# Second attention of a two-layer transformer: the band mask under the score tiles, and the row maxima, done by other instructions

## The chip, the core and the metric

The kernel runs on one core of a Trainium2 chip. Its engines work side by side and meet only at semaphores: TensorE (PE in the rows; PEld is its weight load), VectorE (DVE), ScalarE (ACT), GpSimd (POOL) and SyncE (SP), which here issues the DMAs. The metric is the time of one execution on the device in microseconds, the median of several runs.

## The reference, cut to what matters

Eight sequences of 512 tokens with 256 channels go through two layers of attention, feed-forward and a normalisation after each. The change lies in the attention of the second layer, which looks only at keys within 32 places of the query:

```python
# x: (8, 512, 256); 16 query heads, 4 key heads, 16 channels a head, WINDOW = 64
xq, xk, xv = rope((x @ Wq).reshape(b, s, 16, 16)), rope((x @ Wk).reshape(b, s, 4, 16)), (x @ Wv).reshape(b, s, 4, 16)
scores = einsum('bqhd,bkhd->bhqk', xq, repeat(xk, 4)) / sqrt(16)
mask = abs(idx[:, None] - idx[None, :]) <= WINDOW // 2
attn = softmax(where(mask, scores, -inf))
x = layernorm(x + einsum('bhqk,bkhd->bqhd', attn, repeat(xv, 4)).reshape(b, s, 256) @ Wo)
```

The feed-forward behind it has a shared part and 16 routed experts, of which each token takes four. The experts are picked by a long row of small VectorE instructions.

## The kernel before

The program runs the first attention, the first feed-forward and then `layer1`, the whole second layer, in which attention and feed-forward of different sequences are interleaved. In the profiled execution `layer1` starts at about 1228 us.

The attention of `layer1` is cut into 16 units, two to a sequence (two of the four key heads each), and a unit into 16 beats. A beat has one score tile: two query heads against one block of 128 queries, with the keys of the block and 32 to either side, which is 160 keys for the first and the last block of a sequence and 192 for the other two. The two heads lie side by side in one PSUM bank of 320 or 384 columns. Queries and keys are split in a high and a low part, so that a head has 48 rows of the contraction; the two key heads of a unit use different halves of TensorE's rows.

The score tile (`beat` and `score` of TensorE, matmuls of line 2065) serves one end: VectorE adds the band, 0 inside and -1e37 outside, and takes the largest value of each row (line 1688: for each of the two heads one instruction that adds, writes the tile back and accumulates the maximum, and one that reads the accumulator). At the end of a unit the 32 maxima of each row are negated (`negate`), transposed (line 2096), and put by DMA as two more rows under the queries. The beats of the next unit then form the same scores once more in transposed form with those 50 rows (line 2054), three beats late (`T_BEHIND`), in the middle of the beat between the two score matmuls. ScalarE takes the exponential (line 1927), GpSimd cuts the band out of it by two selects (lines 1599 and 1604), and TensorE multiplies by the values (`attend`, line 2079, eight matmuls of 32 columns of the array for every two beats).

The PSUM banks for all of this are a ring of three: every use waits (`take`) until the engine that read the bank's last use has released it. For a score tile that is VectorE at the end of line 1688.

What stands between the beats is written out by hand in `program`, `attention` and `feed`, in one order for all engines. In units 0 to 3 there is no feed-forward yet; there its weights are split and stored (`prepare`). From unit 4 on each beat is followed by one group of the feed-forward (six matmuls of 512 columns for the gate, the up or the down product, lines 63 and 2184), behind every eighth beat by two. In units 4, 6, 8 and so on the first beats also hold the picking of the experts (`route`, lines 1768 to 1828 of VectorE), and the last normalisation of the sequence before (`norm_out`). Units 16 to 19 have feed-forward alone.

Before the first unit all engines wait until `set_up` has reached `SETS` and the weights are split.

Of the kernel before, what the change touches and what calls it, by code (L numbers as in the profile page):

```python
# [17 lines left out]
BF16 = mybir.dt.bfloat16  # L18
# [4 lines left out]
P = 128  # L23
# [13 lines left out]
class Phase:  # L37
# [5 lines left out]
    def sb(self, name, shape, dt=F32):  # L43
        return self.ctx.enter_context(self.nc.sbuf_tensor(f"{self.name}_{name}", shape, dt))
# [1061 lines left out]
def layer1(nc, x_in, weights, rope_q_in, rope_k_in, band_in, w_tiles, w_router, bias, lower, spread, ident_in,  # L1106
# [4 lines left out]
    with ctx:  # L1111
# [4 lines left out]
        rope_k = sb("rope_k", [P, S])  # L1116
        ident = sb("ident", [P, P])
        band = sb("band", [P, WINDOW])
        x_sb = sb("x", [P, NT, D])
        xt = sb("xt", [P, 2, KD, S], F32R)  # L1120
        rot = sb("rot", [P, 2, S])
# [307 lines left out]
            def output(self, m): pass  # L1429
            def norm_out(self, m, pair, w): pass  # L1430

        SETS = 8
        STACK = 6 * 16
        block = ctx.enter_context(nc.Block())

# [205 lines left out]
        def _(dve):  # L1641
            dve.wait_ge(w_split, 2)
            dve.tensor_tensor(w_hl[:, 1], w_raw, raw(w_hl[:, 0]), ALU.subtract).then_inc(w_split, 1)
            dve.wait_ge(set_up, 7)
            dve.tensor_tensor(router_hl[:, 1], router_sb[:], raw(router_hl[:, 0]), ALU.subtract).then_inc(set_up, 1)
            dve.wait_ge(set_up, SETS)

            class Vector(Stages):
# [29 lines left out]
                def beat(self, u, b, ws, t, wt):  # L1678
                    if u is None:
                        return  # L1680
                    c, i, r = score_tile(b)
                    lo, hi, off = window(i)
                    wide = hi - lo
                    filled(dve, ws)
                    for h in range(2):
                        tile = ps[:, ws % RING, h * wide:(h + 1) * wide]
                        at = 16 * c + 4 * (r + h) + i
                        ins = dve.tensor_tensor_reduce(out=tile, in0=tile, in1=band[:, off:off + wide], scale=1.0,  # L1688
                                                       scalar=-3.0e38, op0=ALU.add, op1=ALU.max,
                                                       accum_out=rowmax[:, u % 2, at:at + 1])  # L1690
                    ins.then_inc(free[ws % RING], 1)
                    self.w_s = ws

                def negate(self, u):
# [306 lines left out]
        def _(pe):  # L2001
# [7 lines left out]
            class Tensor(Stages):  # L2009
# [28 lines left out]
                def beat(self, u, b, ws, t, wt):  # L2038


                    if ws is not None:
                        if b == 0:
                            pe.wait_ge(q_in[u % 2], (u // 2 + 1) * STACK)
                            if u % 2 == 0:
                                pe.wait_ge(k_in[u // 2 % 2], (u // 4 + 1) * STACK)
                        s_bank = take(ws)
                        self.score(u, b, s_bank, 0)
                    if wt is not None:
                        unit, c, tb, r = weight_tile(t)
                        lo, hi, _ = window(tb)  # L2050
                        if t % BEATS == 0:
                            pe.wait_ge(mrow_in, (unit + 1) * 32)
                        on = rows(c, 3 * HD + 2)
                        ins = pe.matmul(take(wt)[:, 0:2 * (hi - lo)],  # L2054
                                        k_st[unit // 2 % 2][on, unit % 2, tb * P:(tb + 1) * P],
                                        q_st[unit % 3][on, r:r + 2, lo:hi], start=True, stop=True)
                        ins.then_inc(full, 1)
                    if ws is not None:
                        self.score(u, b, s_bank, 1).then_inc(full, 1)

                def score(self, u, b, bank, h):
# [2 lines left out]
                    on = rows(c, 3 * HD)  # L2064
                    return pe.matmul(bank[:, h * (hi - lo):(h + 1) * (hi - lo)],  # L2065
                                     q_st[u % 3][on, r + h, i * P:(i + 1) * P],
                                     k_st[u // 2 % 2][on, u % 2, lo:hi], start=True, stop=True)

                def attend(self, step):
                    v, tb = divmod(step, NT)  # L2070
# [230 lines left out]
```

## Time and profile before

| | us |
|---|---|
| median of 3 runs | 2314.55 |
| lowest and highest run | 2313.66 and 2320.45 |
| profiled execution, its own time | 2326.84 |
| its span, from the first to the last instruction | 2324.9 |
| PE busy in the span | 2035.8 |
| DVE busy in the span | 1199.4 |
| ACT busy in the span | 850.4 |
| POOL busy in the span | 563.7 |

The profile has a page on the whole execution, and the trace behind it can be asked by stretches of time (busy time of each engine and the clock that TensorE was granted, as a share of 2.4 GHz), by lines of the kernel, in order of time, and for the chain of waits: the work that ended last, followed back from the last instruction, at each step to what released it or to the instruction before it on its engine. A row on the chain took part in the end; other rows ran beside it. Ends of matmuls are modelled, so that their durations overlap; the pieces of the chain don't.

### The profile page before, as it was taken

The numbers are of one execution on the slowest core, as the hardware profiler recorded it, in microseconds if no ns is written. First come the engines' busy times: TensorE is split into PE (matmuls) and PEld (weight loads), VectorE is DVE, ScalarE is ACT, GpSimd is POOL, SyncE is SP. The second block draws the span as 40 slices with busy tenths as digits, with TensorE's granted clock in tenths as the row PEclk, the third lists the DMA queues.
The fourth block names the chain that finished last, engine by engine and source line by source line (L and its number), as shares of the span: only waits on it lengthen the run. The fifth ranks groups of instructions, "written<-read, shape, count | busy, mean of one in ns | idle before, by whom it ended". The sixth has DMA issues, their size and how long they took to land. (4 is left out here: it accounts for less than half of the span.)

```text
span 2324.9 us, 28593 instructions
## 1 busy us (share of the span) xinstructions
PE 2035.8 (88%) x10176; PEld 1432.8 (62%) x10176; DVE 1199.4 (52%) x3586; ACT 850.4 (37%) x1563; POOL 563.7 (24%) x653
## 2 busy tenths in 40 slices
PE   5999999999599999999992678888989898989877
PEld 3555555555377787777772446666666565756556
DVE  4556656655153433343422455665666656575553
ACT  1444444444254444444441232323223232323212
POOL 1112222122200000000001344443434343434322
PEclk7577778877799999999995657998989898989988
DMA  5443345432220000000003442423233332323222
GB/s 99 65 65 66 56 65 83 74 58 36 69 97 28 28 1 28 28 28 28 12 7 107 111 132 75 103 67 89 74 87 85 78 94 59 100 47 96 64 77 77
DMA packets 95070, 153.40 MB, mean 66 GB/s; under 512 B 10448, under 2 KB 53200, under 8 KB 94928
## 3 DMA queue, kind: packets, MB, share of 16 engines
q1 hardware_dynamic: 94928, 151.57, 27.7%
q8 instruction: 81, 1.33, 0.2%
q14 instruction: 61, 0.50, 0.1%
HBM read 90.71 MB, written 18.87 MB: 47 GB/s over the span
## 5 line engine op out<-in xcount | busy, mean ns | idle before, releaser
L1055 PE MATMUL f_ps<-f_h_hl,f_w 128*128 128x512 f32 x1152 | 298.2, 396 | 8.8 <-DVE f_h_hl L956 6.5
L956 DVE TENSOR_TENSOR f_h_hl<-f_h_f,f_h_hl 128x512 fp32r<-128x512 f32 x192 | 131.7, 691 | 325.2 <-ACT f_h_hl L996 325.2
L488 DVE CUSTOM_DVE_ANT_0 a_ps<-a_ps,a_causal 128x128 f32<-128x128 f32 (+3 forms) x512 | 235.1, 523 | 101.2 <-PE a_ps L637 101.0
L1688 DVE CUSTOM_DVE_ANT_0 l_ps<-l_ps,l_band 128x192 f32<-128x192 f32 (+1 forms) x512 | 164.5, 365 | 213.9 <-PE l_ps L2065 210.1
L1055 PEld LDWEIGHTS f_ps<-f_h_hl,f_w 128*128 128x128 f32 x1152 | 215.7, 188 | 63.9 <-DVE f_h_hl L956 9.7
L558 ACT ACTIVATE a_probs<-a_ps 128x384 f32<-128x384 f32 (+1 forms) x384 | 187.9, 526 | 153.4 <-PE a_ps L650 145.8
L994 ACT ACTIVATE f_h_f<-f_ps,f_b 128x512 f32<-128x512 f32 x192 | 132.2, 688 | 266.0 <-PE f_ps L63 264.8
L63 PE MATMUL l_ps<-l_fxt,l_gu_ring 128*128 128x512 f32 x768 | 209.5, 409 | 0.0
L2065 PE MATMUL l_ps<-l_k_st,l_q_st 48*128 48x192 f32 (+1 forms) x512 | 148.2, 349 | 61.7 <-DVE l_rowmax L1688 20.4
L63 PE MATMUL f_ps<-f_xm,f_w 128*128 128x512 f32 x768 | 200.5, 396 | 0.0
L1632 POOL TENSOR_TENSOR l_h_hl<-l_hidden,l_h_hl 128x512 fp32r<-128x512 f32 x96 | 123.3, 1285 | 294.9 <-ACT l_h_hl L1983 294.9
L434 POOL TENSOR_SCALAR_AFFINE_SELECT a_probs<-a_probs 128x512 f32<-128x512 f32 (+1 forms) x96 | 78.6, 819 | 471.1 <-ACT a_probs L558 471.1
L2065 PEld LDWEIGHTS l_ps<-l_k_st,l_q_st 48*128 48x128 f32 x512 | 98.9, 223 | 151.5 <-issue 94.9
L650 PE MATMUL a_ps<-a_q_st,a_k_st 50*128 50x128 f32 (+3 forms) x512 | 177.1, 426 | 16.9 <-ACT a_probs L558 16.7
L637 PE MATMUL a_ps<-a_k_st,a_q_st 48*128 48x128 f32 (+3 forms) x512 | 168.5, 433 | 25.9 <-DVE a_rowmax L488 13.4
L637 PEld LDWEIGHTS a_ps<-a_k_st,a_q_st 48*128 48x128 f32 x512 | 93.9, 228 | 136.6 <-DVE a_rowmax L488 79.8
L63 PE MATMUL l_ps<-l_fxt,l_gu_res 128*128 128x512 f32 x384 | 130.9, 488 | 51.2 <-DVE l_hidden L1846 48.9
L1927 ACT ACTIVATE l_probs<-l_ps 128x320 f32<-128x320 f32 (+1 forms) x256 | 117.5, 459 | 151.5 <-PE l_ps L2054 81.4
L63 PEld LDWEIGHTS l_ps<-l_fxt,l_gu_ring 128*128 128x128 f32 x768 | 144.3, 193 | 34.5 <-issue 4.7
L63 PEld LDWEIGHTS f_ps<-f_xm,f_w 128*128 128x128 f32 x768 | 143.8, 188 | 34.2
L1983 ACT ACTIVATE l_h_hl<-l_hidden 128x512 fp32r<-128x512 f32 x96 | 60.5, 630 | 259.6 <-DVE l_hidden L1865 241.9
L111 POOL TENSOR_SCALAR f_ln_var<-f_ln_mv 128x4 f32<-128x4 f32 x8 | 1.8, 230 | 585.3 <-DVE f_ln_mv L138 585.3
(207 smaller groups left out, 3477.8 us busy)
## 6 DMA issues: line engine op xcount, KB each, us to landing
l_gu_ring<-gu_scratch SPq DMA_DIRECT2D x64, 512.0 KB, 3.3
l_down_ring<-down_scratch SPq DMA_DIRECT2D x64, 256.0 KB, 3.3
a_q_st<-a_qk SPq DMA_DIRECT2D x96, 128.0 KB, 4.4
a_k_st<-a_qk SPq DMA_DIRECT2D x96, 128.0 KB, 6.8
l_q_st<-l_rot_hl SPq DMA_DIRECT2D x96, 128.0 KB, 4.4
l_x<-x SPq DMA_DIRECT2D x16, 512.0 KB, 4.0
f_stage<-in_f_w_dram SPq DMA_DIRECT2D x6, 1024.0 KB, 5.7
a_x<-in_x_dram SPq DMA_DIRECT2D x8, 512.0 KB, 4.0
```

The lines of the kernel that those rows point to most:

```text
L63: ins = pe.matmul(out, w[:, i, k, wcols], x[:, j, k, xcols], start=(n == 0), stop=(n == 3 * blocks - 1))
L488: ins = dve.tensor_tensor_reduce(out=tile, in0=tile, in1=causal[:, S - wide:S], scale=1.0, scalar=-3.0e38, op0=ALU.add, op1=ALU.max, accum ...
L558: act.activation(probs[:, at % 3, r, 0:wide], ps[:, 3 + k % 2, 0:wide], ACT.Exp, scale=HD ** -0.5).then_inc(t_free, 1)
L637: ins = pe.matmul(ps[:, k % 3, col:col + wide], q_st[st][on, h // 2, i * P:(i + 1) * P], k_st[st][on, h // 2, 0:wide], start=True, stop=True)
L650: ins = pe.matmul(ps[:, 3 + k % 2, col:col + width(tb)], k_st[st][on, h // 2, tb * P:(tb + 1) * P], q_st[st][on, h // 2, tb * P:S], start= ...
L956: dve.tensor_tensor(h_hl[:, r, 1, 0], h_f[:, r], raw(h_hl[:, r, 0, 0]), ALU.subtract)\
L994: act.activation(h_f[:, r], ps[:, j % 4], ACT.Relu, bias=b1_sb[:, j:j + 1]).then_inc(h_free, 1)
L1055: ins = pe.matmul(ps[:, 4 + k], w2_hl[:, a, j, k * P:(k + 1) * P], h_hl[:, r, b, 0], start=(j == 0 and i == 0), stop=(j == TILES0 - 1 and ...
L1632: pool.tensor_tensor(h_hl[:, r, 1], hidden[:, r], raw(h_hl[:, r, 0]), ALU.subtract).then_inc(h_lo, 1)
L1688: ins = dve.tensor_tensor_reduce(out=tile, in0=tile, in1=band[:, off:off + wide], scale=1.0, scalar=-3.0e38, op0=ALU.add, op1=ALU.max, acc ...
L1927: act.activation(probs[:, step % 3, r:r + 2, 0:hi - lo], ps[:, wt % RING, 0:2 * (hi - lo)].rearrange("p (h s) -> p h s", h=2), ACT.Exp, sc ...
L2065: return pe.matmul(bank[:, h * (hi - lo):(h + 1) * (hi - lo)], q_st[u % 3][on, r + h, i * P:(i + 1) * P], k_st[u // 2 % 2][on, u % 2, lo:h ...
```

## The change

For each score tile TensorE first multiplies the identity by the band, both in bfloat16, with the band once for each of the two heads. That is one matmul of 320 or 384 columns over all 128 rows, which fills the tile's bank with the mask. The two score matmuls then add to it. It stands at the head of the beat, behind the wait for the bank. VectorE takes the maxima of both heads by one `tensor_reduce` of the tile, which it no longer writes. Two casts at the start of the layer make the 16-bit identity and band; they stand in VectorE's set-up ahead of the last instruction that the other engines wait for, and `SETS` counts them.

```diff
+        band_b = sb("band_b", [P, 2, WINDOW], BF16)
+        ident_b = sb("ident_b", [P, P], BF16)
-        SETS = 8
+        SETS = 10
             dve.wait_ge(set_up, 7)
+            dve.tensor_copy(ident_b[:], ident[:]).then_inc(set_up, 1)
+            dve.tensor_copy(band_b[:], band[:].unsqueeze(1).broadcast_to([P, 2, WINDOW])).then_inc(set_up, 1)
             dve.tensor_tensor(router_hl[:, 1], router_sb[:], raw(router_hl[:, 0]), ALU.subtract).then_inc(set_up, 1)
...
                     filled(dve, ws)
-                    for h in range(2):
-                        tile = ps[:, ws % RING, h * wide:(h + 1) * wide]
-                        at = 16 * c + 4 * (r + h) + i
-                        ins = dve.tensor_tensor_reduce(out=tile, in0=tile, in1=band[:, off:off + wide], scale=1.0,
-                                                       scalar=-3.0e38, op0=ALU.add, op1=ALU.max,
-                                                       accum_out=rowmax[:, u % 2, at:at + 1])
-                    ins.then_inc(free[ws % RING], 1)
+                    out = rowmax[:, u % 2].rearrange("p (c r i) -> p c r i", c=2, i=NT)[:, c, r:r + 2, i]
+                    dve.tensor_reduce(out, ps[:, ws % RING, 0:2 * wide].rearrange("p (h s) -> p h s", h=2), AX.X, ALU.max)\
+                       .then_inc(free[ws % RING], 1)
...
                         s_bank = take(ws)
+                        lo, hi, off = window(score_tile(b)[1])
+                        pe.matmul(s_bank[:, 0:2 * (hi - lo)], ident_b[:], band_b[:, :, off:off + hi - lo], start=True,
+                                  stop=False)
                         self.score(u, b, s_bank, 0)
...
-                                     k_st[u // 2 % 2][on, u % 2, lo:hi], start=True, stop=True)
+                                     k_st[u // 2 % 2][on, u % 2, lo:hi], start=False, stop=(h == 1))
```

Nothing else is moved. On TensorE, in the beats of a unit with feed-forward (in the trace these run at about 1606 to 1611 us), a group of the feed-forward, a score tile and the next group stand like this before (the transposes of line 2017 belong to the next sequence's input):

```order
2041 L2184 MATMUL l_ps<-l_h_hl,l_down_ring 128x512 x6
2042 L2065 MATMUL l_ps<-l_k_st,l_q_st 128x192
2043 L2054 MATMUL l_ps<-l_q_st,l_k_st 128x320
2044 L2065 MATMUL l_ps<-l_k_st,l_q_st 128x192
2045 L63 MATMUL l_ps<-l_fxt,l_gu_ring 128x512 x6
```

The same place on TensorE after, where the lines have moved by three:

```order
2175 L2187 MATMUL l_ps<-l_h_hl,l_down_ring 128x512 x6
2176 L2048 MATMUL l_ps<-l_band_b,l_ident_b 128x384
2177 L2068 MATMUL l_ps<-l_k_st,l_q_st 128x192
2178 L2057 MATMUL l_ps<-l_q_st,l_k_st 128x320
2179 L2068 MATMUL l_ps<-l_k_st,l_q_st 128x192
2180 L63 MATMUL l_ps<-l_fxt,l_gu_ring 128x512 x6
```

The mask's matmul stands between the feed-forward's matmuls, which use all 128 rows as it does, and the score's, which use one half of the rows.

In the units without feed-forward score tiles stand close behind each other and behind `attend`. On TensorE in unit 1 before:

```order
1603 L2065 MATMUL l_ps<-l_k_st,l_q_st 128x160
1604 L2079 MATMUL l_ps<-l_probs,l_v_aug 32x160 x4
1605 L2065 MATMUL l_ps<-l_k_st,l_q_st 128x160
1606 L2054 MATMUL l_ps<-l_q_st,l_k_st 128x384
1607 L2065 MATMUL l_ps<-l_k_st,l_q_st 128x160 x2
1608 L2054 MATMUL l_ps<-l_q_st,l_k_st 128x384
```

And the same beats of unit 1 on TensorE after:

```order
1638 L2068 MATMUL l_ps<-l_k_st,l_q_st 128x160
1639 L2082 MATMUL l_ps<-l_probs,l_v_aug 32x160 x4
1640 L2048 MATMUL l_ps<-l_band_b,l_ident_b 128x320
1641 L2068 MATMUL l_ps<-l_k_st,l_q_st 128x160
1642 L2057 MATMUL l_ps<-l_q_st,l_k_st 128x384
1643 L2068 MATMUL l_ps<-l_k_st,l_q_st 128x160
1644 L2048 MATMUL l_ps<-l_band_b,l_ident_b 128x320
1645 L2068 MATMUL l_ps<-l_k_st,l_q_st 128x160
1646 L2057 MATMUL l_ps<-l_q_st,l_k_st 128x384
```

Here the mask's 128-row matmul comes between half-row matmuls that followed each other directly.

On VectorE, at the end of the picking of the experts in one sequence (about 1573 us in the trace), the rows read like this before:

```order
1910 L1776 TENSOR_REDUCE l_rank<-l_beats 128x64
1911 L1823 SCALAR_TENSOR_TENSOR l_chosen<-l_rank,l_score 128x64
1912 L1826 TENSOR_REDUCE l_total<-l_chosen 128x4
1913 L1828 TENSOR_SCALAR l_total<-l_total 128x4
1914 L1688 ISA l_ps,l_rowmax<-l_ps,l_band 128x160
1915 L1688 ISA l_rowmax 128x1
1916 L1688 ISA l_ps,l_rowmax<-l_ps,l_band 128x160
1917 L1688 ISA l_rowmax 128x1
1918 L1846 SCALAR_TENSOR_TENSOR l_hidden<-l_hidden,l_ps 128x512
```

And the same rows on VectorE after:

```order
1564 L1776 TENSOR_REDUCE l_rank<-l_beats 128x64
1565 L1823 SCALAR_TENSOR_TENSOR l_chosen<-l_rank,l_score 128x64
1566 L1826 TENSOR_REDUCE l_total<-l_chosen 128x4
1567 L1828 TENSOR_SCALAR l_total<-l_total 128x4
1568 L1690 TENSOR_REDUCE l_rowmax<-l_ps 128x2
1569 L1846 SCALAR_TENSOR_TENSOR l_hidden<-l_hidden,l_ps 128x512
```

Four instructions ahead of the feed-forward's gate product (line 1846) have become one, at the same place.

## Rows read from the trace of the kernel before

**Rows 1.** The page: PE busy; then the granted clock in 40 slices, tenths.

```profile
PE 2035.8 (88%) x10176; PEld 1432.8 (62%) x10176; DVE 1199.4 (52%) x3586; ACT 850.4 (37%) x1563; POOL 563.7 (24%) x653
...
PEclk7577778877799999999995657998989898989988
```

**Rows 2.** Stretches: start and end, length, busy time (and count) by engine, clock, DMA.

```profile
1273.00:1430.00 157.00, 118.23 (x557) 79.48 (x558) 79.24 (x327) 44.05 (x95) 65.39 (x76) 0.61 0.45 122
...
1545.00:1575.00 30.00, 20.72 (x117) 14.58 (x109) 26.83 (x74) 6.80 (x14) 10.40 (x12) 0.93 0.27 53
1575.00:1590.00 15.00, 15.00 (x56) 9.93 (x56) 5.38 (x24) 4.75 (x10) 4.96 (x6) 0.58 0.01 1
...
1430.00:2140.00 710.00, 640.54 (x3535) 454.93 (x3533) 444.75 (x1408) 215.13 (x439) 291.59 (x340) 0.92 0.30 80
2140.00:2325.00 185.00, 147.21 (x694) 109.22 (x693) 92.53 (x190) 45.56 (x87) 53.73 (x57) 0.88 0.22 71
```

**Rows 3.** The chain of waits by line, 1273 to 1430 us, share of that stretch.

```profile
by line: PE l_ps L63 23.2%; PE l_ps L2065 8.5%; PE l_ps L2079 6.7%; issue 5.5%; DMA l_q_st<-l_mrow 5.0%; POOL l_rot L1573 4.9%; PE l_ps L2054 3.8%; DMA l_q_st<-l_rot_hl 3.4%; POOL l_x L1626 3.1%; ACT l_probs L1927 2.9%; DVE l_rot L1661 2.7%
```

**Rows 4.** The chain of waits by line, 1430 to 2140 us, share of that stretch.

```profile
by line: PE l_ps L63 34.2%; PE l_ps L2184 11.8%; PE l_ps L2065 7.3%; PE l_ps L2079 4.8%; PE l_ps L2054 2.7%; issue 2.7%; PE l_ps L2166 2.0%; PE l_ps L2089 2.0%; DVE l_hidden L1846 1.9%; DVE l_ps L1688 1.9%; DVE l_beats L1770 1.9%; POOL l_ro
```

**Rows 5.** The chain in order of time at full clock: start, us, what.

```profile
1607.57 1.39 PE l_ps L2184 x6
1608.96 0.28 PE l_ps L2065
1609.24 0.06 PE l_ps L2054
1609.30 0.05 PE l_ps L2065
```

**Rows 6.** The chain behind the picking of the experts, at half clock.

```profile
1577.89 0.43 PE l_ps L2065
1578.32 0.35 PE l_ps L2054
1578.67 0.13 PE l_ps L2065
1578.80 2.86 PE l_ps L63 x6
...
1590.17 0.43 PE l_ps L2166
```

**Rows 7.** In order of time, PE: start, us, line, tiles, shape, [idle before, releaser].

```profile
1541.80 2.49 PE L63 MATMUL l_ps<-l_router_hl,l_fxt 128*128 128x16 f32 x21
...
1574.96 2.93 PE L63 MATMUL l_ps<-l_fxt,l_gu_res 128*128 128x512 f32 x6 [5.22 <-DVE l_hidden L1846]
```

**Rows 8.** In order of time, weight loads: ahead of a score tile, and at set-up.

```profile
1608.88 0.18 PEld L2065 LDWEIGHTS l_ps<-l_k_st,l_q_st 48*128 48x128 f32 x1 [0.36 <-issue]
...
1344.19 0.28 PEld L2065 LDWEIGHTS l_ps<-l_k_st,l_q_st 48*128 48x128 f32 x1 [0.60 <-ACT l_probs L1927]
...
1244.68 1.57 PEld L2017 LDWEIGHTS l_ps<-l_ident,l_x 128*128 128x128 f32 x8 [25.18 <-DVE l_router_hl L1645]
```

**Rows 9.** DVE in order of time: one score tile of 192 keys.

```profile
1609.44 0.36 DVE L1688 CUSTOM_DVE_ANT_0 l_ps<-l_ps,l_band 128x192 f32<-128x192 f32 x1
...
1610.03 0.14 DVE L1688 DVE_READ_ACCUMULATOR2_ANT l_rowmax<- 128x1 f32 x1
```

**Rows 10.** DVE by line and shape, 1430 to 2140 us: count, busy, mean ns, idle before.

```profile
L1688 DVE CUSTOM_DVE_ANT_0 l_ps<-l_ps,l_band 128x192 f32<-128x192 f32 x192 | 65.1, 382 | 92.9 <-PE l_ps L2065 92.9
L1688 DVE CUSTOM_DVE_ANT_0 l_ps<-l_ps,l_band 128x160 f32<-128x160 f32 x188 | 57.6, 348 | 79.7 <-PE l_ps L2065 79.0
...
L1776 DVE TENSOR_REDUCE l_rank<-l_beats 128x64 f32<-128x1024 f32 x6 | 7.3, 1220 | 0.2
...
L1826 DVE TENSOR_REDUCE l_total<-l_chosen 128x4 f32<-128x64 f32 x6 | 1.3, 220 | 0.2
```

**Rows 11.** Line 2065 from 1430 to 2140 us: why TensorE was idle before it.

```profile
  issue: 68.3, 167
```

## The prediction

> **What bounds the kernel now.** I read the page first: PE is busy for 88% of the span, and its granted clock is lower in places [rows 1]. As ends of matmuls are modelled, that share alone doesn't say that TensorE is the bound, so I went to the stretches. The change touches units 0 to 15 of `layer1` alone, 1273 to 2140 us, and these fall into three kinds [rows 2]. In units 0 to 3 (1273 to 1430) PE is busy for 118 of 157 us at a clock of 0.61, so it runs mostly at the lower of its two levels, 1.2 GHz. In the rest, 1430 to 2140, it is busy for 641 of 710 us at 0.92. Inside that lie stretches like 1545 to 1575, where the experts are picked and DVE is busy for 26.8 of 30 us; they occur six times, as the large reduction of the picking does [rows 10]. Behind each comes a stretch like 1575 to 1590, in which PE is busy throughout, at 0.58.
>
> The chain of waits then says what the end hangs on. From 1430 to 2140 TensorE's lines hold 65% of it by those listed, the score tile's line 2065 holds 7.3%, and the DVE line that the change shortens, 1688, holds 1.9% [rows 4]. In units 0 to 3 the four largest TensorE lines hold 42%, 2065 among them 8.5%; the rest are DMAs, GpSimd, ScalarE; 1688 is below the last one listed, 2.7% [rows 3]. So the change takes work from an engine that is seldom on the chain and gives some to the one that mostly is.
>
> **The change part by part.** *The added matmul, at full clock.* No matmul of 16-bit operands is in this trace, so it is bounded by neighbours. Six matmuls of 512 columns take 1.39 us on the chain, 0.232 each [rows 5]; 21 of 16 columns take 2.49 us, 0.119 each [rows 7]: a matmul with its own weight load costs at least that. For 320 and 384 columns in equal number, 352 on average, a straight line between the two gives 0.195 us, and the 512-column row alone in proportion gives 0.160. I take 0.160, from the row that is nearer in columns. From below it can be nothing: the score tile's first weight load finds PEld idle for 0.36 us [rows 8], and over 1430 to 2140 this kind of idle time before line 2065 is 68.3 us in 167 cases, 0.41 each [rows 11]; a matmul could fall into it. I don't count on that, because the row ahead of the score is a full-array group, and the mask's matmul joins that group; the gap should then stand behind the mask instead of ahead of it. From above, one matmul that overlaps with nothing takes 0.43 us on the chain (line 2166, 512 columns [rows 6]); I take 0.40.
>
> How many are on the path: 7.3% of 710 us are 51.8 us of line 2065 on the chain. A visit at full clock holds 0.28 + 0.05 us of it [rows 5], one at half clock 0.43 + 0.13 [rows 6]. Three visits at half clock follow each picking, so 18 in all, 10.1 us; the other 41.7 us at 0.33 to 0.36 are some 120 visits, together 138 of the 192 tiles. The others lie beside the picking, where DVE sets the pace and the matmul costs nothing; that cover goes if the picking gets shorter by more than the waits there, 5.22 us in the case shown [rows 7]. At half clock 512 columns take 2.86 / 6 = 0.48 us [rows 6], in proportion 0.33. So 120 x 0.160 + 18 x 0.33 = 19.2 + 5.9 = **25.1 us**, between 0 and 62.
>
> *The added matmul in units 0 to 3.* 8.5% of 157 us are 13.3 us of line 2065; at 0.56 to 0.60 a visit, 23 of 64 tiles are on the chain. Each pays 0.33 us at least. Here the mask stands among matmuls on half of the rows or on 32 columns (the two places in unit 1, above), so that a gap may be added: behind such a group the score's weight load was idle for 0.60 us and took 0.28 itself [rows 8]. The ends are 0 and 0.33 + 0.60; I take 0.45, near the lower price since ScalarE, not the array, is the releaser of that gap. 23 x 0.45 = **10.4 us**, between 0 and 21. A rule speaks against the change here: the Trainium skill, "TensorEngine Tiling (Array Packing)", section "Key Properties", says that changing the tiling mode drains TensorE. The trace agrees that the weight load waits at such a place (0.36 us [rows 8]) but not for how long a drain alone would be. With a whole 0.36 us for each of two more changes the price would be near 1 us a visit and this term 24 us in place of 10.
>
> *The shorter reduction.* A tile of 192 keys takes from 1609.44 to 1610.17, 0.73 us, by two adding instructions and two reads of the accumulator [rows 9]; one of 160 keys less by twice the difference of 382 and 348 ns, 0.66 us [rows 10]. A `tensor_reduce` of 1024 elements takes 1.220 us and one of 64 takes 0.220 [rows 10], 1.04 ns an element, so 384 take 0.55 us and 320 take 0.49. That these read SBUF and the new one reads PSUM I neglect; both adding instructions read PSUM and have the same price per element (34 ns for 32). A quarter is saved. On the chain 1688 has 13.5 us from 1430 to 2140 [rows 4] and at most 4.2 before [rows 3]; with the accumulator reads, listed apart, near 20. A quarter is **5 us**, and if only the listed part counts, 3.4. Off the chain each bank comes free some 0.18 us sooner, which TensorE mostly doesn't wait for. Over all 256 tiles the saving is 45 us at most, if DVE were the bound everywhere, against which speaks that DVE sat idle for 172 us before 1688 until line 2065 was done [rows 10].
>
> *The casts.* They stand in VectorE's set-up, ahead of the instruction for which PE's first weight load waited [rows 8]. 128 and 384 elements at 1.04 ns and some 0.15 us each make **0.7 us**, on the path. The wait that they share is not new.
>
> The sum is 25.1 + 10.4 - 5 + 0.7 = **+31.2 us**. The profiled execution took 2326.84 us (span 2324.9 and 1.9 around it), 0.5% above the median of the runs. It would be 2358.0; by the same ratio the median goes from 2314.55 to **2345**.
>
> **The rivals.** *TensorE gets the full clock more often: faster.* The mechanism is in the rows: the clock is at half where PE waited for others before (5.22 us of idle time, then six matmuls in 2.93 us [rows 7]) or does half-row work between waits (0.61 over units 0 to 3 [rows 2]). The mask is one more full-array matmul in each beat. Were the whole of it at full clock: in units 0 to 3, 78% of the time is at half clock (0.61 lies between 0.5 and 1), of 66 us of TensorE on the chain [rows 3] that are 52, and 26 would be saved; behind the pickings 84% of 15 us, 12.6, and half of that six times, 38 us. All 64 us would give 2326.84 + 31 - 64 = 2294, a median of 2282; it decides when half of it happens, 32 us, near 2314. For it speaks that PE has little idle time in these stretches; against it, that from 1575 to 1590 it was granted 0.58 although PE was busy throughout [rows 2], with full-array groups of 2.86 us in it [rows 6], beside which another 0.33 us a beat is little. The Trainium skill says in "TensorE: Matmul & The Clock Gate", Part 1, that the lower clock is the default and activity releases it; the rows agree in kind, and by that rule alone the sign of this term is a gain.
>
> *The matmul falls into the gap.* Then the term of 25.1 is gone, the one of 10.4 shrinks to a few us, and the sum is near 0: 2314. For it speaks the gap of 0.41 us before most score tiles; against it, that the same gap is needed between the array's modes afterwards.
>
> *The matmul overlaps with nothing.* At 0.40 us a visit at full clock and twice that at half, 48 + 14 + 20 - 4 = +78 us, a median of 2392. For it speaks that the score matmuls add to the same bank that it fills; against it, that groups of six that add to one bank run at 0.232 us a matmul.
>
> That the reduction saves nothing, a form of the change not doing what it says, would add the 5 us: 2350, inside the forecast's range.
>
> **How the numbers follow.** The forecast, with a part of a gain or loss of the clock, spans 2322 to 2370 and has 0.67. The clock at half or more of its worth has 0.15 (0.08 faster, 0.07 the same), the gap 0.08 (0.05 the same, 0.01 faster, 0.02 slower), full price 0.10. About 0.3% is what a measurement of this kernel can tell from no change, so the bounds are 2307.6 and 2321.5: faster 0.09, same 0.12, slower 0.79. For 8 in 10 the range reaches from 2316 to 2372, and leaves out the faster cases (0.09), some of those without change (0.04) and the full price (0.07).
>
> **What would show it.** In the profile after: the mask's matmul with 0.15 to 0.20 us of the chain per visit at full clock; the reduction at 0.49 and 0.55 us; the stretch without scores (2140 to the end) as long as before, 185 us; between two pickings some 4 us more than before; units 0 to 3 longer by about 10 us. I would be wrong if the granted clock of units 0 to 3 or of the stretch behind a picking rose well above 0.61 and 0.58, if the gap ahead of the score's weight load vanished as the mask's matmul appeared, or if DVE's line lay on the chain far more than 20 us.

## The result and the profile after

The changed kernel takes 2336.74 us in the median (20 runs, 2324.85 to 2359.56), the kernel before beside it 2314.53 us (20 runs). The ratio is 1.0092, with a 95% interval of 1.0067 to 1.0116: slower, by about 21 us. The forecast was 2345 us and slower. The profiled execution of after took 2359.56 us, the longest of the 20, so its differences to the profile of before are read by stretch and not as one sum.

The page of after, in the lines that answer to [rows 1] and to the groups of the change (columns as on the page of before):

```profile
PE 2091.2 (89%) x10432; PEld 1457.2 (62%) x10432; DVE 1162.5 (49%) x2820; ACT 855.9 (36%) x1563; POOL 562.3 (24%) x653
PEclk7587877876699999999995566998999898989998
PE 32%; DVE 8%; POOL 2%; issue 2%; ACT 2%; DMA 1%; SPq 1%; POOLq 0%; ACTq 0%; DVEq 0%
L2048 PE MATMUL l_ps<-l_band_b,l_ident_b 128*128 128x320 bf16 (+1 forms) x256 | 95.1, 372 | 53.4 <-DVE l_rowmax L1690 16.7
```

256 matmuls came to PE, and VectorE is busy for 37 us less. A matmul's own duration (372 ns) is modelled and overlaps with its neighbours; what it costs is on the chain. At full clock, one beat (start, us, what):

```profile
1922.26 0.18 PE l_ps L2048
1922.44 0.28 PE l_ps L2068
1922.72 0.06 PE l_ps L2057
1922.78 0.05 PE l_ps L2068
```

and at half clock, behind a picking:

```profile
1609.35 0.29 PE l_ps L2048
1609.64 0.43 PE l_ps L2068
1610.07 0.35 PE l_ps L2057
1610.42 0.13 PE l_ps L2068
```

The mask is 0.18 us at full clock and 0.29 at half, and the three pieces behind it are those of before to 0.01 us [rows 5, 6]. The gap that before had ahead of the score tile [rows 8] did not take the mask in. The weight loads of the same beat (idle time before them in brackets):

```profile
1922.10 0.10 PEld L2048 LDWEIGHTS l_ps<-l_band_b,l_ident_b 128*128 128x128 bf16 x1 [0.28 <-issue]
1922.37 0.18 PEld L2068 LDWEIGHTS l_ps<-l_k_st,l_q_st 48*128 48x128 f32 x1 [0.17 <-issue]
```

VectorE by line and shape, 1430 to 2140 us (count, busy, mean ns, idle before), and the first weight load of the layer:

```profile
L1690 DVE TENSOR_REDUCE l_rowmax<-l_ps 128x2 f32<-128x384 f32 x95 | 52.9, 557 | 102.1 <-PE l_ps L2068 101.2
L1690 DVE TENSOR_REDUCE l_rowmax<-l_ps 128x2 f32<-128x320 f32 x93 | 45.7, 491 | 95.7 <-PE l_ps L2068 95.7
```

```profile
1255.53 1.56 PEld L2017 LDWEIGHTS l_ps<-l_ident,l_x 128*128 128x128 f32 x8 [25.74 <-DVE l_router_hl L1649]
```

The reductions take 0.49 and 0.56 us, from PSUM, and PE's first load waits 0.56 us longer than before [rows 8].

**Where the time went.** Three stretches of after: units 0 to 3 (from the split of the attention's weights to the transpose of unit 3's negated maxima), unit 4 up to its picking, and the four periods from the second picking to the sixth (start and end, length, busy by engine, clock, DMA):

```profile
1252.80:1447.70 194.90, 149.21 (x656) 94.42 (x657) 75.54 (x138) 45.52 (x98) 69.62 (x80) 0.60 0.40 107
1447.70:1483.10 35.40, 33.12 (x152) 23.47 (x151) 19.73 (x38) 7.68 (x16) 9.70 (x11) 0.74 0.07 13
1603.40:2095.10 491.70, 449.39 (x2544) 316.88 (x2544) 286.52 (x578) 150.57 (x300) 199.63 (x232) 0.94 0.30 80
```

The first and the third of these in before:

```profile
1242.40:1425.80 183.40, 125.27 (x591) 85.80 (x592) 84.83 (x331) 45.36 (x97) 69.80 (x79) 0.60 0.43 113
1571.90:2063.50 491.60, 444.32 (x2416) 316.27 (x2416) 305.35 (x961) 147.03 (x300) 200.25 (x232) 0.90 0.31 80
```

Units 0 to 3 are 11.5 us longer. The four periods are as long as before, 491.7 and 491.6 us, though the mask is on the chain there. The chain by line from 1603.4 to 2095.1 us in after:

```profile
by line: PE l_ps L63 33.6%; PE l_ps L2187 11.0%; PE l_ps L2068 7.2%; PE l_ps L2082 4.5%; PE l_ps L2048 3.8%; issue 2.7%; PE l_ps L2057 2.7%; PE l_ps L2169 2.1%; POOL l_rot L1575 2.1%; PE l_ps L2092 2.0%; DVE l_beats L1770 1.8%; DVE l_rowmax
```

3.8% of 491.7 are 18.7 us, 4.7 in a period. What balances them is the last column but two: the granted clock rose from 0.90 to 0.94. Length times clock is the length that the stretch would have at full clock if all of it hung on TensorE. It is 491.6 x 0.90 = 442 us before and 491.7 x 0.94 = 462 after: 20 us more for TensorE, and no later end.

10.4 us of the two profiles' difference of 32.9 lie ahead of `layer1`, in the first attention and feed-forward, which the change doesn't touch; over all profiles here that part takes 1233 to 1253 us. The 6.6 us in unit 4 (28.8 us before) came and went: a second profile of after has 29.6 us there, and e10 below, which changes nothing on TensorE, has 34.1.

**Time is product over clock.** Each run comes with its span and its mean granted clock. For the kernel before the product of the two hardly varies: four visits gave means of 1995.3, 1995.4, 1994.6 and 1995.9 us, with a standard deviation of 2.4 to 3.8 from run to run, while the spans vary by 10 us and more. So most of a run's chance, and much of what follows, is the clock. I use the product as a measure of TensorE's work, in us at full clock. It would be the kernel's time at full clock only if every stretch hung on TensorE, which units 0 to 3 do not. One execution of e3 (4336 us) and two of the kernel before beside e10 (2341 us each) stand far from the others and are left out of the ratios, clocks and products. For all kernels (clock: mean over the runs, in brackets the kernel before on the same chip; after was timed without spans of before, whose clock is worked out from its median, 1995.3 / 2312.6):

```
kernel                              ratio   interval           clock            product   against 1995.3
after                               1.0092  1.0067 to 1.0116   0.868  (0.863)   2028.8    +33.5
e1   mask, maxima as before         1.0080  1.0051 to 1.0109   0.865  (0.858)   2028.4    +33.1
e2   one reduction, no mask         0.9929  0.9896 to 0.9962   0.863  (0.858)   1994.3     -1.0
e10  the same without the casts     0.9939  0.9904 to 0.9974   0.866  (0.861)   1994.8     -0.5
e8   two reductions, no mask        0.9982  0.9954 to 1.0010   0.860  (0.858)   1995.7     +0.4
e3   the change from unit 4 on      1.0014  0.9988 to 1.0040   0.868  (0.858)   2021.8    +26.5
e4   the change in units 0 to 3     1.0062  1.0037 to 1.0087   0.854  (0.858)   1998.8     +3.5
e5   mask twice                     1.0232  1.0192 to 1.0273   0.870  (0.860)   2064.2    +68.9
e7   mask in 32 bits                1.0112  1.0066 to 1.0158   0.863  (0.858)   2028.1    +32.8
e6   32 columns on all rows         1.0065  1.0034 to 1.0096   0.855  (0.860)   1996.3     +1.0
e9   32 columns on half rows        1.0158  1.0127 to 1.0189   0.849  (0.858)   2003.3     +8.0
```

### The profile page after: what moved, and what is told of

Its sections match the earlier page's. It is cut to its first block and busy times, and to the rows that moved or that the text cites. A ratio compares the mean times of both kernels' runs of the same rounds, so it can differ in the third digit from the quotient of the medians.

```text
span 2357.8 us, 28339 instructions
## 1 busy us (share of the span) xinstructions
PE 2091.2 (89%) x10432; PEld 1457.2 (62%) x10432; DVE 1162.5 (49%) x2820; ACT 855.9 (36%) x1563; POOL 562.3 (24%) x653
## 5 line engine op out<-in xcount | busy, mean ns | idle before, releaser
L1690 DVE TENSOR_REDUCE l_rowmax<-l_ps 128x2 f32<-128x320 f32 (+1 forms) x256 | 133.8, 524 | 256.6 <-PE l_ps L2068 253.1
L2048 PE MATMUL l_ps<-l_band_b,l_ident_b 128*128 128x320 bf16 (+1 forms) x256 | 95.1, 372 | 53.4 <-DVE l_rowmax L1690 16.7
```

The lines of the kernel that those rows point to most:

```text
L1690: dve.tensor_reduce(out, ps[:, ws % RING, 0:2 * wide].rearrange("p (h s) -> p h s", h=2), AX.X, ALU.max)\
L2048: pe.matmul(s_bank[:, 0:2 * (hi - lo)], ident_b[:], band_b[:, :, off:off + hi - lo], start=True, stop=False)
```

## The experiments

**e1 and e2: each part alone.** e1 keeps the mask's matmul and takes the maxima as before (the band is added twice):

```diff
-                    dve.tensor_reduce(out, ps[:, ws % RING, 0:2 * wide].rearrange("p (h s) -> p h s", h=2), AX.X, ALU.max)\
...
+                    for h in range(2):
...
+                        ins = dve.tensor_tensor_reduce(out=tile, in0=tile, in1=band[:, off:off + wide], scale=1.0,
...
```

> The mask's matmul is added as in the changed kernel, but VectorE takes the maxima by the instructions of before (it adds the band a second time, which changes no maximum that counts). The array-path theory: each matmul costs its piece of the chain, the reduction gave back about 5 us, so this is 5 us slower than the changed kernel, near 1.012 of the kernel before. The rival, that the shorter reduction hides much of the matmul's cost: 15 to 20 us slower than the changed kernel, 1.016 to 1.018.

e2 keeps the single reduction, and nothing lays the band under the tile:

```diff
-                        pe.matmul(s_bank[:, 0:2 * (hi - lo)], ident_b[:], band_b[:, :, off:off + hi - lo], start=True,
-                                  stop=False)
```

> No mask at all: no added matmul, and one reduction of both heads over all keys of the tile, masked or not. The band is left out of the maxima; any upper bound of the row will do for them, so the softmax stays the same. Array-path theory: the reduction alone is worth about 5 us, 0.998 of the kernel before. The rival, that VectorE's shorter reduction is worth much more: 15 to 25 us, 0.989 to 0.994.

e1 came out at 1.008, below what either expectation had for it, and level with after: on top of the mask the shorter reduction gives nothing that these times can show. Their intervals reach 0.003 to either side, 7 us, so that the times alone don't tell nothing from the 5 us forecast; the products below do. e2 came out at 0.993: without the mask it gives 16 us. The four periods in e1:

```profile
1590.70:2082.13 491.43, 443.61 (x2544) 313.43 (x2544) 304.46 (x960) 150.15 (x300) 199.59 (x232) 0.94 0.31 80
```

and in e2:

```profile
1581.92:2053.41 471.49, 424.30 (x2416) 302.96 (x2416) 284.25 (x577) 146.81 (x300) 199.83 (x232) 0.95 0.32 84
```

Either part alone raises the clock from 0.90 to about 0.94, and both together get no more than that. Without the mask the rise shortens four periods by 20 us; with it, it pays for the mask. The products of the table agree: the mask is +33 us with the old maxima and +34.5 with the new ones (after against e2), the reduction -1 without the mask and nothing with it. So VectorE's saving takes nothing off the product; its gain comes with a higher granted clock.

**e3 and e4: the change in one part of the units.** One condition on the unit's number is put around both halves of the change, from unit 4 on in e3 and below it in e4:

```diff
+                    if u >= 4:
...
                         dve.tensor_reduce(out, ps[:, ws % RING, 0:2 * wide].rearrange("p (h s) -> p h s", h=2), AX.X, ALU.max)\
...
+                        if u >= 4:
                             pe.matmul(s_bank[:, 0:2 * (hi - lo)], ident_b[:], band_b[:, :, off:off + hi - lo], start=True,
```

> The change in units 4 to 15 alone; units 0 to 3 as before. Array-path theory: 25 us for the matmuls less 4 for the reduction, 1.009 of the kernel before, which is nearly all of the change's cost. The rival, that TensorE's clock comes back sooner behind the pickings and returns the matmuls' time: at most 7 us, 1.003 or less.

> The change in units 0 to 3 alone; units 4 to 15 as before. Array-path theory: 10 us, 1.004 to 1.005. The rival of the clock, by which the cost stays in the first units and in the one behind them: 11 to 18 us, 1.005 to 1.008.

e3 is level with before, as the rival of the clock had it, although its product is 26.5 us up: the clock, 0.868 against 0.858, gives it nearly all back. e4 is slower by 0.6% with a product of only +3.5: its units 0 to 3 are as long as in after,

```profile
1244.66:1439.01 194.35, 149.57 (x655) 94.77 (x656) 75.80 (x141) 45.48 (x98) 69.61 (x80) 0.60 0.40 107
```

11 us more at a clock of 0.60, where a microsecond of product costs 1.7 us, and no clock comes back. So most of the loss that the whole change is left with is that of units 0 to 3.

**e5: the mask twice.** A second copy of the matmul adds the band again; the products show whether a price is right when the clock hides it.

```diff
+                        pe.matmul(s_bank[:, 0:2 * (hi - lo)], ident_b[:], band_b[:, :, off:off + hi - lo], start=False,
+                                  stop=False)
```

> The changed kernel with the mask's matmul made twice for each tile (the band is added twice, which changes no maximum). Theory of the clock: between two pickings the first matmul of a tile was paid for by half-clock stretches that it removed; few are left to remove, so the second one costs its piece of the chain, 4 to 5 us a period of 123 us, and 14 to 18 us in units 0 to 4: 1.024 to 1.028 of the kernel before. The rival, that TensorE has room for such matmuls there (they fill gaps): the period stays near 123 us and only units 0 to 4 pay: 1.015 to 1.018.

1.0232 lies between the two expectations, close under the first. The product rose by 68.9 us, twice 33.5 and 2 more: the price is additive. The clock rose with the first matmul only (0.868 and 0.870 over the run), so that most of the second is paid, 1.4% of the 1.7% by which the product rises over that of after. The four periods are now 14 us longer:

```profile
1597.69:2103.07 505.38, 462.80 (x2672) 316.31 (x2672) 286.53 (x577) 153.47 (x300) 199.75 (x232) 0.95 0.30 78
```

**e6 and e9: is it the columns, or the change of mode?** Both are the kernel before with one more matmul of 32 columns ahead of each score tile, which overwrites its result. In e6 it is the identity on all 128 rows:

```diff
+                        pe.matmul(s_bank[:, 0:32], ident_b[:], band_b[:, 0, 0:32], start=True, stop=True)
```

> The kernel before with one matmul of 32 columns of the identity by the band at the place of the mask's, whose result the score overwrites; VectorE as before. Theory of the clock: a short matmul gives TensorE's array little work, so the half-clock stretches between two pickings stay (granted clock near 0.90 over the period) and it costs 0.10 to 0.12 us at each of the 23 visits on the chain: the period is 125 to 126 us, the whole 1.007 to 1.010 of the kernel before. The rival, that the mask's matmul fell into the gap ahead of the score's weight load: the period stays at 123 us and the whole is 1.000 to 1.004.

In e9 it uses the score's own queries, keys and half of the rows:

```diff
+                        pe.matmul(s_bank[:, 0:32], q_st[u % 3][rows(c, 3 * HD), r, i * P:(i + 1) * P],
+                                  k_st[u // 2 % 2][rows(c, 3 * HD), u % 2, 0:32], start=True, stop=True)
```

> The kernel before, and ahead of each score tile a matmul of 32 columns on the score's own half of the rows (the same queries by the tile's keys), whose result the score overwrites. It adds one matmul with its weight load and no change of the array's mode. The same with the identity on all 128 rows was at 1.0065. If what is dear is the change of mode ahead of the score tile (in units 0 to 3 above all), this run is at 1.000 to 1.003, and units 0 to 3 are longer by under 4 us. Rival: a matmul with its weight load costs at least 0.12 us wherever it stands, mode or not; then this run is at 1.005 to 1.009 as well, and units 0 to 3 are longer by some 8 us.

One beat at full clock on the chain, in e6:

```profile
1731.72 0.03 PE l_ps L2051
1731.75 0.28 PE l_ps L2070
1732.04 0.06 PE l_ps L2059
1732.10 0.05 PE l_ps L2070
```

and in e9, where the first piece of a group of half-row matmuls carries its gap:

```profile
1738.47 0.21 PE l_ps L2052
1738.68 0.16 PE l_ps L2061
1738.84 0.12 PE l_ps L2072 x2
```

Before has 0.39 us for such a beat [rows 5], e6 0.42, e9 0.49. On all rows 32 columns cost 0.03 us and 384 cost 0.18, so 352 columns are 0.15, 0.43 ns each; hardly anything is left for a fixed part. On the score's own half rows, with no change of mode, 32 columns cost 0.10. So the change of mode is not what is dear: the matmul that stays in the score's mode is the dearer one. Why it is dearer is not shown; its weights are also wider (a load of 0.18 us in e9, 0.10 in e6). The Trainium skill, "TensorEngine Tiling (Array Packing)", "Key Properties", has a drain at each change of mode; no run here shows a price for it on the chain, where the score tile's first piece is 0.28 us with a matmul on all rows ahead of it [rows 5] and with the added ones of after and e6.

Both expectations for e9 fall, for it lies above them; e6 lies between its two, and is slower although its product is up by 1.0 us only. Over the whole run the clock goes the other way here: 0.855 against 0.860 in e6, 0.849 against 0.858 in e9, the lowest of all. In e9's units 0 to 3, which are 6.8 us longer than in before, it was 0.57 (0.60 and 0.58 in the two profiles of before):

```profile
1252.24:1442.42 190.18, 140.01 (x656) 100.99 (x657) 86.00 (x333) 45.52 (x97) 70.00 (x80) 0.57 0.41 109
```

The four periods tell another story. In e6 and in e9:

```profile
1573.14:2057.52 484.38, 438.48 (x2544) 321.70 (x2544) 304.46 (x961) 147.47 (x300) 199.59 (x232) 0.92 0.31 82
1592.59:2087.26 494.67, 450.49 (x2544) 326.13 (x2544) 304.44 (x961) 148.93 (x300) 200.02 (x232) 0.92 0.30 80
```

Both have 0.92 there, above the 0.90 of before, and e6's periods are 7 us shorter than those of before, where one expectation had them longer and the other as long. So in this stretch the clock is higher with the short matmuls as well, by less than with the wide ones, and the mean over the run is lost elsewhere; where e6 loses its 15 us is not shown, since its profiled execution (2324.10 us) is 13.6 us under its median. The Trainium skill, "TensorE: Matmul & The Clock Gate", Part 1, says that activity releases the clock; the four periods fit that, the means over the whole run of e6 and e9 don't.

**e7: the mask in 32 bits.** Identity and band are cast to fp32r in place of bfloat16.

```diff
-        band_b = sb("band_b", [P, 2, WINDOW], BF16)
-        ident_b = sb("ident_b", [P, P], BF16)
+        band_b = sb("band_b", [P, 2, WINDOW], F32R)
+        ident_b = sb("ident_b", [P, P], F32R)
```

> The changed kernel with the mask's two operands in fp32r, 32 bits wide, in place of bfloat16; everything else as in the changed kernel. If a matmul on the chain is paid for by its columns alone, as the straight line of the prediction has it, nothing changes: 1.007 to 1.011 of the kernel before. Rival: 16 bits are part of the price, because the weight load of the mask takes 0.10 us in 16 bits and 0.18 us where a score tile's is 32 bits wide, and in units 0 to 3 this load is not hidden. Then some 0.08 us on up to 64 visits there and on part of 138 behind them: 1.011 to 1.016.

1.0112 lies where the two expectations meet, and its interval covers both. The product, 0.7 us below that of after, speaks for the first: the columns are the price, and no price of the mask's width shows.

**e8 and e10: whose gain is the reduction's?** e8 takes the maxima by one reduction a head, without the band and without the mask:

```diff
...
+                        ins = dve.tensor_reduce(rowmax[:, u % 2, at:at + 1], ps[:, ws % RING, h * wide:(h + 1) * wide], AX.X, ALU.max)
```

> No mask's matmul; VectorE takes each head's maximum by a reduction of its own, so two instructions a tile in place of one, and the band isn't added (the maxima are then over all 160 or 192 keys of the tile, which bounds the softmax as well; the band is still cut out behind the exponential). The run with one reduction and no mask was at 0.993. Theory A: that gain is VectorE's time, 0.73 us a tile before and 0.55 us with one reduction. Two reductions have the fixed part of about 0.15 us twice, so about 0.70 us a tile, and the gain is nearly gone: 0.998 to 1.001. Rival B: the gain comes from what goes with the band's addition, the write back to PSUM and the reads of the accumulator, or from a changed pace that gives more of the full clock; then it stays at 0.991 to 0.995, and the granted clock between two pickings is near 0.94 as it was with one reduction.

e10 is e2 without the casts, timed once more:

> The kernel before with one change: one reduction takes the maxima of both heads, over all keys of the tile; no mask's matmul, no casts, the band is not added (it is still cut out behind the exponential). If the 0.993 of one reduction without mask was a gain of the edit, it comes again and is 0.0002 better, the 0.56 us of the casts: 0.990 to 0.996. Rival: it was the phase in which that chip ran, as the units' start came out 6 us longer in one profile of the changed kernel and not in another; then 0.998 to 1.002. By the two reductions at 0.998, VectorE's time is the theory; the granted clock between two pickings should then be near 0.94 again and VectorE's share of the chain near 32 us of 118.

e8 gives 0.998, where theory A had it, but not for theory A's reason. Its reductions by line and shape, as above, and one tile in order of time:

```profile
L1691 DVE TENSOR_REDUCE l_rowmax<-l_ps 128x1 f32<-128x192 f32 x192 | 59.3, 351 | 92.3 <-PE l_ps L2066 92.3
1654.60 0.62 DVE L1691 TENSOR_REDUCE l_rowmax<-l_ps 128x1 f32<-128x192 f32 x2 [2.54 <-PE l_ps L2066]
```

The two overlap and take 0.62 us a tile, not the expected 0.70, against 0.56 for the single one and 0.73 before [rows 9]. So more than half of the saving is there. The four periods of e8 and of e10:

```profile
1583.35:2065.20 481.85, 434.08 (x2416) 309.12 (x2416) 293.15 (x704) 146.80 (x300) 200.12 (x232) 0.92 0.31 82
1588.89:2060.58 471.69, 424.65 (x2416) 303.26 (x2416) 284.75 (x576) 146.74 (x300) 199.81 (x232) 0.94 0.32 84
```

VectorE is busy for 305, 293 and 285 us in before, e8 and e10, and the periods take 491.6, 481.9 and 471.7 us: somewhat over half of the saving on VectorE comes with half of the gain. e10's ratio, 0.9939, has the gain of e2 again. Over the whole kernel e8 keeps less of it, 4 us. In its profile the stretch ahead, from unit 4 to the second picking, takes 6 us more than in before at a lower clock; it does so in e10 too. Before, then e8, then e10:

```profile
1454.60:1571.90 117.30, 104.35 (x604) 74.71 (x604) 75.98 (x241) 36.62 (x75) 50.02 (x58) 0.96 0.33 85
1459.87:1583.35 123.48, 111.92 (x604) 79.57 (x604) 73.43 (x177) 36.78 (x75) 50.00 (x58) 0.89 0.31 83
1465.63:1588.89 123.26, 111.86 (x604) 79.53 (x604) 71.55 (x144) 36.83 (x75) 49.86 (x58) 0.89 0.31 81
```

So the gain goes with the time on VectorE where the periods show it, and it comes with the clock: the product of e2, e8 and e10 is that of before to 1 us, and the ratios follow the clock (0.860 against 0.858 in e8, 0.866 against 0.861 in e10). Two rivals stand. From before to e8 the write back to PSUM and the reads of the accumulator go as well, and only the step from e8 to e10 is without them; and the intervals of e8 and e10 overlap, so that for the whole kernel the part of VectorE's time is likely and not proved. e2 and e10 beat both kernels, about 15 us under before. The row's largest value is then taken over all 160 or 192 keys of the tile; it bounds the softmax as well, and the band is still cut out behind the exponential. A key outside the band that scores far above those inside would make all the exponentials that are kept small; no run here varies the input to test that.

**r1 and r2: both kernels profiled once more.**

> The kernel before once more, for a second profile. If the half-clock stretches belong to the kernel's own pace, the periods between two pickings are 122.7 to 123.2 us again, at 0.90, and half clock ends within 14 us of its start in unit 4. If they are chance, both differ.

> The changed kernel once more, for a second profile. If the clock belongs to the kernel's pace: periods between two pickings of 120 and 125 us by turns, at 0.92 to 0.97, and some 40 us of half clock at the start of unit 4. If it is chance, both differ.

The four periods of before took 491.60 us at 0.90 again; those of after 488.40 us at 0.95:

```profile
1592.00:2080.40 488.40, 444.80 (x2544) 314.08 (x2544) 286.20 (x576) 150.61 (x300) 199.74 (x232) 0.95 0.30 81
```

So in two profiles each the clock of these stretches came again to 0.01 and their length to 4 us. Two signs expected of r2 did not come: its four periods are 122.5, 125.3, 120.4 and 120.3 us, not 120 and 125 by turns, and the half clock at the start of unit 4 was gone (29.6 us).

## Where the prediction held and where it failed

- **The mask at full clock** held: 0.18 us a visit (0.15 to 0.18 in other beats) against the 0.160 taken, 0.29 at half clock against 0.33. From 1452 to 2172 us, where the stretch that the sum is for lies in after, L2048 holds 4.0% of the chain, 28.8 us, against 25.1. That it doesn't fall into the gap, and that it doesn't stand alone at 0.40, held too. A premise did not: 21 matmuls of 16 columns at 0.119 us each were read as the least that a matmul with its weight load costs, and e6's 32 columns add 0.03. e3's product, +26.5, is this term.
- **The mask in units 0 to 3** held as a sum, 11 us against 10.4, but not in its make-up. The chain by line there, 1252.8 to 1447.7 us in after:

```profile
by line: PE l_ps L63 22.5%; PE l_ps L2068 12.1%; PE l_ps L2048 8.5%; issue 7.8%; PE l_ps L2082 6.7%; DMA l_q_st<-l_rot_hl 5.3%; POOL l_rot L1575 4.6%; PE l_ps L2057 3.8%; PE l_ps L2017 3.2%; SPq L1483 3.1%; PE l_ps L2092 2.5%; ACT l_probs L
```

  L2048 holds 16.6 us and the score line 23.6, up from 13.3 [rows 3]; the DMA of the maxima and a GpSimd line [rows 3] are no longer among those listed. TensorE took places on the chain that others had held: 23 visits was too few (16.6 us at the 0.29 of a visit at half clock are some 57), and what they displaced was not counted.
- **The reduction** failed. Its durations were right (0.49 and 0.55 us forecast, 0.49 and 0.56 measured), but not the step from its rows on the chain to 5 us. A quarter of the chain's rows would come off only if nothing else were late by as much. The product shows -1.0 us without the mask, and e1 against after shows nothing on top of it. What the shorter work is worth, 15 us, comes by the clock and only without the mask.
- **The casts** were 0.56 us against 0.7.
- **The clock** was the rival left out of the sum, and it came in part. The sum without it would have been too low, not too high: +33.5 us of product at before's clock of 0.863 are 38.8 us, a ratio of 1.0168. The measured 1.0092 leaves 0.0076, some 17 us, that the clock gave back. The prediction put its whole worth at 64 us, half of it as the point from which it decides; a quarter came. Its place was half right: units 0 to 3 stayed at 0.60, where 26 us of the 64 were; the rise was behind the pickings and later in the periods.
- **The marks.** The mask's 0.15 to 0.20 us, the reduction's durations and the 10 us of units 0 to 3 held, and from the seventh picking on, where no scores are, both kernels take 152.5 us. "Between two pickings some 4 us more" failed, at none, since the sign that was to prove me wrong came: a higher clock in the 15 us behind a picking, before at 0.58 [rows 2], in after at the second and the third of the six (0.69 and 0.89):

```profile
1606.50:1621.50 15.00, 15.00 (x63) 9.94 (x64) 5.48 (x13) 5.63 (x11) 5.45 (x7) 0.69 0.02 2
1732.00:1747.00 15.00, 14.49 (x73) 9.45 (x74) 6.49 (x15) 5.89 (x12) 6.11 (x8) 0.89 0.01 2
```

  The next two were 0.69 and 0.88 in after, 0.57 both in before. The reading of before was itself too even: behind the first and the sixth picking it has 0.88 and 0.70 already, so that of the 38 us counted for six pickings some 32 were to be had, by the same working.

The median, 2336.74, came out 8 us under the forecast: too little for the mask's price at before's clock and too much for the reduction, 7 to 8 us together, and a return of clock of some 17 us that was not in it. The two pull in opposite ways, and so the forecast is nearer than its terms; that part of it was luck.

**How the clock comes back at one place** can be read some 65 us behind a picking (the third in before, the fourth in after), where 24 matmuls of 64 columns stand between two groups. Before (PE in order of time: start, us, line, shape):

```profile
1760.49 1.54 PE L2184 MATMUL l_ps<-l_h_hl,l_down_ring 128*128 128x512 f32 x6
1761.96 0.35 PE L2065 MATMUL l_ps<-l_k_st,l_q_st 48*128 48x192 f32 x1
...
1762.35 2.87 PE L63 MATMUL l_ps<-l_w_hl,l_xt 128*128 128x64 f32 x24
1765.05 2.82 PE L63 MATMUL l_ps<-l_fxt,l_gu_ring 128*128 128x512 f32 x6
```

The six matmuls behind the 24 short ones take 2.82 us: half clock. After:

```profile
1915.87 1.54 PE L2187 MATMUL l_ps<-l_h_hl,l_down_ring 128*128 128x512 f32 x6
1917.25 0.34 PE L2048 MATMUL l_ps<-l_band_b,l_ident_b 128*128 128x384 bf16 x1
...
1917.91 2.87 PE L63 MATMUL l_ps<-l_w_hl,l_xt 128*128 128x64 f32 x24
1920.61 1.65 PE L63 MATMUL l_ps<-l_fxt,l_gu_ring 128*128 128x512 f32 x6
```

The same six take 1.65 us, at full clock; one wide matmul has been added ahead of the 24. That this matmul's work is the reason is argued and not shown: a matmul elsewhere also shifts the time at which each group runs, and e2 gets as much clock over the four periods with nothing added to TensorE. What decides between the two levels at such a place is open.

## What to carry to other kernels

Multiply each run's span by its granted clock before explaining a difference: here the product told a price of 33 us to within a few, which the times hid, and showed that a gain of 15 us came with the clock and not with less work on TensorE. Read it by stretch too: e6's mean clock was lower than before's while that of its four periods was higher. In a kernel like this one, where TensorE's lines hold most of the chain, a constant mask that VectorE can add beside it should not be given to TensorE; better to ask whether it is needed at all, as the row maxima did not need it. A shorter step on an engine off the path may still pay, but it should be tried alone, since its gain was gone once TensorE's work grew.

## What was not expected of the hardware

- A product of span and clock that repeats to some 3 us of 1995 while times spread by 10 us and more.
- A matmul of 32 columns on all 128 rows added 0.03 us ahead of a half-row group, one on the group's own half rows 0.10.
- Matmuls of 320 and 384 columns came with a higher mean clock of the run (by 0.005 to 0.010 where they ran from unit 4 on), matmuls of 32 columns with a lower one (by 0.005 and 0.009), though both had a higher one in the four periods of their profiles (0.94 to 0.96 and 0.92, against 0.90 before).
- Two `tensor_reduce` of 192 elements in a row, 0.35 us each, took 0.62 us together.
- `tensor_reduce` reads PSUM at the price that it has from SBUF: 66 ns for 64 elements more, 1.03 ns each, against 1.04 [rows 10].
